# Output products, statistics and gates of both attentions one step sooner, gated tiles ahead of the last copies and additions, smaller weight pieces

## Chip, cores and metric

The kernel runs on the 8 cores of one Trainium2 chip. Each core takes 2 of the 16 sequences, with all weights, and nothing is exchanged between cores. The metric is the device time of one execution in microseconds: that of the slowest core.

## What is computed

x has the shape (16, 256, 128). Six sublayers follow one another, each on a layer norm of x, in float32:

```python
x = x + 0.5 * L0_ffn(norm(x))      # F0: 8 experts of 512, top 2 of a softmax, and one shared expert, relu squared
x = x + L0_attn(norm(x))           # A0: 16 heads of 64, each query sees the last 64 keys
x = x + 0.5 * L0_ffn(norm(x))      # F0
x = x + 0.5 * L1_ffn(norm(x))      # F1: 64 experts of 64, top 8 by affinity plus bias, sigmoid weights; shared expert; silu
x = x + L1_attn(norm(x))           # A1: 16 heads of 8 in 4 groups, window of 64, biases
x = x + 0.5 * L1_ffn(norm(x))      # F1
```

In F0 the token is scaled with its gate before the expert's first product (relu squared of g·x is g² times that of x, so the kernel uses the root of the gate). In F1 the gate multiplies the hidden values.

## The kernel before

Each core works on two items (its sequences, 256 tokens each). The phases are F0, A0, F0, F1, A1, F1, and in each phase item 0 comes before item 1. Every engine has its own program, written out by hand: its order within an engine is the order of the loops, and engines meet at semaphores that count finished steps. An engine that waits holds up everything that its program has behind the wait. `Signal.at(ph, it, k)` is the count at which step k of an item is done.

**Feed-forward.** An F0 item has 18 units of two 128-row chunks, an F1 item 17. In unit c TensorE does the up product, then the down product of unit c − 5 (`LAG`, at the start of an item that of the item before). A product of weights and tokens is three products of fp32r halves (`three`): a weight is split into hi (a copy, by GpSimd, `pieces_hi`) and lo (what is left, by VectorE, `pieces_lo` two units later). In F1 the down weights of the units in `WHOLE` (7 to 15) are used unsplit, from `w1d`, which lies where `w1hi` lies. Weights come in pieces of up to 768 columns through a ring of four stage buffers, whose DMAs SP's queue issues (`piece_in`). In F0 each pair of experts needs a gated copy of the tokens: `gated_x` on GpSimd (first expert) and ScalarE (second), `turn_xe` on TensorE, `xe_hi_of` on ScalarE, `xe_lo_of` on VectorE, then the pair's up products. In F1 the gates are turned (`turn_cw`), copied by ScalarE (`cwt_of`), written to HBM and read back as `spread` tiles for units 7 to 16; for units 1 to 6 TensorE spreads them (`cb`).

**Attention.** An item has 16 steps, one head each, and item 1 has 7 more to drain. In step u: scores of heads u and u + 1 on TensorE (even u), mask and maximum on VectorE (`mask_of`), exponentials on ScalarE (`exp_of`), the reciprocal of the sums of head u − 2 on VectorE (`rsum_of`), the normalization on GpSimd (`norm_of`), the turn of head u − 4 on TensorE (`turn_p`, line 1739), its copy `pt`, and in odd steps the products of heads u − 7 and u − 6 (`pv_of_two`, line 1762). ScalarE copies finished head groups (`o_out`, line 979).

While item 1 of an attention runs, the output product of item 0 is done (`y_part`, line 1705, from step `y_step`, in `y_steps` parts), VectorE adds it to x (`y_of`, line 1308, step `y_step + y_steps`), and the next feed-forward's item 0 is prepared at fixed steps: statistics (`A_STATS`, VectorE, until line 1053), rstd (`A_RSTD`, GpSimd, line 676), xn (`A_XN`, VectorE, line 1058), turn and hi (`A_XT`, TensorE line 1391 and ScalarE line 777), lo (`A_XT`, VectorE, line 1064), route (`A_ROUTE`, TensorE, line 1412), then the gate operations of `GATE_DVE` (VectorE; 9 for F0, 15 for F1), `GATE_ACT` (ScalarE) and `GATE_SQRT` (GpSimd), and the first up products (`A_UPS`). Within a step VectorE's order is mask, reciprocal, pt, `y_of`, statistics, xn, lo, gates; GpSimd's is rstd, root, normalization; TensorE's is scores, turn, products of two heads, route, turn of xn, jobs, output product, up product. The output product of item 1 comes in the first units of the next phase (`Y_UNITS`), its addition in unit `Y_ADD`.

Of the kernel before, what the change touches and what calls it, by code (L numbers as in the profile page):

```python
# [12 lines left out]
ALU = mybir.AluOpType  # L13
# [8 lines left out]
P = 128  # L22
# [121 lines left out]
class Attention:  # L144
# [49 lines left out]

A0 = Attention("A0", 2, DH0, 3, 9, 5, [
    (0, "QK", 4, 0), (1, "QK", 5, 0), (2, "QK", 6, 0), (3, "QK", 7, 0), (7, "V", 2, 0), (8, "V", 3, 0),
    (9, "QK", 0, 1), (10, "QK", 1, 1), (12, "QK", 2, 1), (13, "QK", 3, 1), (14, "V", 0, 1), (15, "V", 1, 1)])
A1 = Attention("A1", 4, DH1, 2, 10, 6, [
    (0, "QK", 2, 0), (3, "QK", 3, 0), (8, "QK", 0, 1), (9, "V", 0, 1), (12, "QK", 1, 1), (15, "V", 1, 1)],
# [19 lines left out]

A_STATS, A_RSTD, A_XN, A_XT, A_ROUTE = 12, 12, 14, 16, 17  # L220
A_UPS = {"A0": (18, 20), "A1": (18, 20, 21)}
A_ACTS = (20, 22)


GATE_ACT = {("F0", "F0"): 12, ("F0", "F1"): 12, ("F1", "F1"): 12, ("A0", "F0"): 18, ("A1", "F1"): 17}
GATE_SQRT = {("F0", "F0"): 13, ("A0", "F0"): 19}
GATE_DVE = {
# [5 lines left out]
}  # L233
# [36 lines left out]
def build(nc, x_in, w0_in, w0d_in, router_in, wqkv_in, wout_in, w1_in, bias1_in, const_in, sel_in,  # L270
          wa1_in, bqk1_in, wo1_in, brow1_in, rows_dram, out):
    with ExitStack() as ctx:
# [274 lines left out]
        def flat(t):  # L547
            return t[:].rearrange("p c k -> p (c k)")
# [5 lines left out]
        PA0 = add_pieces(wqkv_in, wqkv_hi[:], wqkv_lo[:], even(3 * HEADS * DH0), lambda n: (0, 1, 3 + 3 * n))  # L554
        P1 = add_pieces(w1_in, flat(w1hi), flat(w1lo), even(NC1 * 256),
                        lambda n: (2, (3 + 5 * n // 2) // NU0, (3 + 5 * n // 2) % NU0))
        PA1 = add_pieces(wa1_in, wa1_hi[:], wa1_lo[:], even(1024 + P), lambda n: (3, 0, 8 + 4 * n))
# [19 lines left out]
        def _(sp):  # L577
            xv = x_in.rearrange("b (u p) d -> p (b u) d", p=P)
            ov = out.rearrange("b (u p) d -> p (b u) d", p=P)
            def piece_in(i):  # L580
                dram, _, _, n = pieces[i]
                if i >= STAGES:

                    sp.wait_ge(w_lo, i - STAGES + 1)
                sp.dma_start(stage[:, i % STAGES, 0:n], dram).then_inc(dma_stage[i % STAGES], 16)

# [28 lines left out]

            sp.wait_ge(w_lo, P1[1])
            for c in WHOLE:
# [36 lines left out]
        def _(pool):  # L654
# [3 lines left out]
            def pieces_hi(ph, it, step):  # L658

                for i in piece_at.get((ph, it, step), ()):  # L660
                    if i in BY_ACT:
                        continue
                    _, hi, _, n = pieces[i]
                    pool.wait_ge(dma_stage[i % STAGES], 16 * (i // STAGES + 1))
                    if i in range(*P1):

                        pool.wait_ge(y_done.sem, y_done.at(2, 0, 0))
                    if i == PA1[0]:

                        pool.wait_ge(down_done.sem, down_done.at(3, 0, 0))  # L670
                    nc.gpsimd.tensor_scalar(hi, stage[:, i % STAGES, 0:n], 1.0, 1.0, ALU.mult, ALU.mult).then_inc(w_hi, 1)

# [100 lines left out]
        def _(act):  # L773
# [108 lines left out]
            def piece_hi(i):  # L882
                _, hi, _, n = pieces[i]
                act.wait_ge(dma_stage[i % STAGES], 16 * (i // STAGES + 1))
                nc.scalar.activation(hi, stage[:, i % STAGES, 0:n], ACT.Copy).then_inc(w_hi_by_act, 1)

# [17 lines left out]
            def f1_item(ph, it):  # L904
                for c in range(NU1):
                    if is_ffn(preceding(ph, it)) or c >= len(A_ACTS):
                        act_of(ph, it, c, ACT.Silu)
                    if c == (0 if is_ffn(preceding(ph, it)) else 1):
                        cwt_of(ph, it)
# [72 lines left out]
            def attention_item(ph, it):  # L982
# [4 lines left out]
                for u in steps(it):  # L987
# [7 lines left out]
                    if u == GATE_ACT.get(route_kind(ph, nxt)):  # L995
                        gate_act_of(*nxt)
                    out_of = late(u, O_LAG, ph, it)
                    if out_of and (out_of[1] + 1) % a.group == 0:
                        o_out(ph, a, out_of[0], out_of[1] // a.group)
                    if (ph, it, u) == (1, 1, HEADS + O_LAG - 1):  # L1000
                        gated_x(ph + 1, 0, 0)
                    if it and u in A_ACTS:
# [21 lines left out]
        def _(dve):  # L1024
# [351 lines left out]
        def _(pe):  # L1376
# [239 lines left out]
            def f1_item(ph, it):  # L1616
# [4 lines left out]
                for c in range(NU1):  # L1621
# [289 lines left out]
```

## Time and profile before

| | |
|---|---|
| runs | 411.78, 388.42, 389.56 us; median 389.56 |
| profiled execution | 388.82 us, span of its slowest core 386.9 us, 1.9 us around it |
| TensorE (PE) busy | 365.2 us, 94% of the span |
| weight loads (PEld) | 316.5 us, 82% |
| ScalarE (ACT) | 269.7 us, 70% |
| VectorE (DVE) | 231.5 us, 60% |
| GpSimd (POOL) | 123.5 us, 32% |
| chain that ended last | PE 67%, DVE 11%, issue 11%, ACT 7%, POOL 4% |

The first F0 takes up to about 78 us of the span, A0 to 143, F0 to 206, F1 to 270, A1 to 325, the last F1 the rest. A row of waits names the line that waited, who released it, the sum, the number and the longest wait in us. A row of the timeline gives start and duration, and in brackets how long the engine had been idle and who ended that. Matmuls are pipelined and overlap in these rows. PEclk is the granted clock of TensorE as a share of 2.4 GHz, 0.5 is 1.2 GHz.

### The profile page before, as it was taken

To read this page: it belongs to the slowest core of one execution; us is meant where nothing else is said; L and a number is where in the kernel's file an instruction comes from. 1 tells how busy PE (TensorE), PEld (TensorE's weight loads), DVE (VectorE), ACT (ScalarE), POOL (GpSimd) and SP (SyncE) were. 2 spreads that over 40 slices of the span, in tenths; PEclk is the share of its full clock that TensorE was granted. 3 is DMA by queue.
4 is the path that set the end of the run, shared out by engine and by line. 5 is a ranking of instruction groups with operands and counts; after the bars stand their busy time and mean duration, and the time that the engine had idled before them with its cause. 6 is when DMAs were issued, how large, how long until landed. Compare 5 with 4: busy or idle time off the path is not lost.

```text
span 386.9 us, 8008 instructions; the slowest of 8 cores (384.7 to 386.9 us)
## 1 busy us (share of the span) xinstructions
PE 365.2 (94%) x2674; PEld 316.5 (82%) x2674; DVE 231.5 (60%) x795; ACT 269.7 (70%) x667; POOL 123.5 (32%) x233
## 2 busy tenths in 40 slices
PE   8899999999999888999999999999799979999996
PEld 6799989977777568998999988998576656999995
DVE  4644433266556634375565986954958865876852
ACT  3797887587776566889788665654859957665641
POOL 2743430134344443357312400210648740110100
PEclk9999999999999999999999999999779999999999
DMA  7974022000000000334024621630000000540630
GB/s 161 321 206 125 0 83 83 1 1 3 2 1 2 3 0 11 107 90 122 22 63 122 167 81 56 143 84 1 0 2 3 2 1 3 160 118 14 185 95 15
DMA packets 16811, 25.70 MB, mean 66 GB/s; under 512 B 2209, under 2 KB 7970, under 8 KB 16770
## 3 DMA queue, kind: packets, MB, share of 16 engines
q1 hardware_dynamic: 16770, 25.19, 23.7%
q8 instruction: 22, 0.36, 0.4%
q14 instruction: 19, 0.16, 0.1%
HBM read 24.66 MB, written 0.52 MB: 65 GB/s over the span
## 4 chain that ended last, share of the span: by engine, by line
PE 67%; DVE 11%; issue 11%; ACT 7%; POOL 4%; DVEq 0%; ACTq 0%; POOLq 0%
PE bank L1379 10%; PE bank L1507 10%; PE bank L1380 9%; PE bank L1381 9%; PE bank L1509 6%; PE bank L1739 4%; PE bank L1762 3%; PE bank L1705 3%; PE bank L1728 2%; ACT probs L938 2%; DVE masked L1279 2%; PE bank L1730 2%; PE bank L1386 2%; PE bank L1612 1%; DVE h L1247 1%
## 5 line engine op out<-in xcount | busy, mean ns | idle before, releaser
L835 ACT ACTIVATE r_f<-bank 128x512 f32<-128x512 f32 (+1 forms) x140 | 81.8, 586 | 41.3 <-PE bank L1381 38.9
L938 ACT ACTIVATE probs<-masked,negmax 128x128 f32<-128x128 f32 (+1 forms) x128 | 53.6, 421 | 20.5 <-DVE negmax L1279 19.9
L758 POOL TENSOR_SCALAR probs<-probs,rsums 128x128 f32<-128x128 f32 (+1 forms) x128 | 51.2, 414 | 44.8 <-DVE rsums L1293 44.4
L1279 DVE CUSTOM_DVE_ANT_0 masked<-bank,consts 128x128 f32<-128x128 f32 (+1 forms) x128 | 36.0, 318 | 38.3 <-PE bank L1730 37.6
L1507 PE MATMUL bank<-h,w0d 128*128 128x256 f32 x224 | 57.8, 380 | 1.0 <-ACT acc_sb L785 1.0
L1379 PE MATMUL bank<-xehi,w0hi 128*128 128x256 f32 x128 | 44.6, 348 | 2.1 <-DVE xelo L1184 2.1
L1379 PE MATMUL bank<-xthi,w1hi 128*128 128x256 f32 x132 | 43.2, 327 | 0.0
L1191 DVE TENSOR_TENSOR hlo<-h_f,hhi 128x512 fp32r<-128x512 f32 (+1 forms) x44 | 30.7, 699 | 19.0 <-POOL hhi L704 16.9
L1507 PEld LDWEIGHTS bank<-h,w0d 128*128 128x128 f32 x224 | 38.4, 190 | 4.2 <-ACT h L849 1.3
L1380 PE MATMUL bank<-xtlo,w1hi 128*128 128x256 f32 x132 | 37.3, 282 | 0.0
L1381 PE MATMUL bank<-xthi,w1lo 128*128 128x256 f32 x132 | 37.2, 282 | 0.0
L676 POOL TENSOR_TENSOR rstd<-var,nhalf 128x2 f32<-128x2 f32 x12 | 10.5, 872 | 81.5 <-DVE var L1053 81.4
L849 ACT ACTIVATE h<-r_f 128x512 f32<-128x512 f32 x56 | 35.3, 632 | 1.3
L1509 PE MATMUL bank<-h,w1d 128*128 128x256 f32 x144 | 36.1, 380 | 0.0
L1380 PE MATMUL bank<-xelo,w0hi 128*128 128x256 f32 x128 | 36.1, 282 | 0.0
L1381 PE MATMUL bank<-xehi,w0lo 128*128 128x256 f32 x128 | 36.0, 281 | 0.0
L1739 PE MATMUL bank<-consts,probs 128*128 128x128 f32 x192 | 33.1, 293 | 2.7 <-ACT pt L927 1.2
L1247 DVE TENSOR_TENSOR h<-spread,r_f 128x512 f32<-128x512 f32 x36 | 26.0, 740 | 14.2 <-ACT r_f L835 14.1
L857 ACT ACTIVATE hhi<-h_f 128x512 fp32r<-128x512 f32 (+1 forms) x32 | 19.3, 604 | 16.2 <-DVE h_f L1250 9.2
L1739 PEld LDWEIGHTS bank<-consts,probs 128*128 128x128 f32 x192 | 21.6, 146 | 9.9 <-POOL probs L758 4.2
L1379 PEld LDWEIGHTS bank<-xehi,w0hi 128*128 128x128 f32 x128 | 24.2, 189 | 3.8 <-DVE xelo L1184 1.9
L1509 PEld LDWEIGHTS bank<-h,w1d 128*128 128x128 f32 x144 | 25.2, 190 | 2.4
(172 smaller groups left out, 926.9 us busy)
## 6 DMA issues: line engine op xcount, KB each, us to landing
spread<-rows SPq DMA_DIRECT2D x40, 256.0 KB, 5.0
stage<-in_w SPq DMA_DIRECT2D x16, 384.0 KB, 3.2
w0d<-in_w0d SPq DMA_DIRECT2D x4, 384.0 KB, 8.1
stage<-in_wqkv SPq DMA_DIRECT2D x4, 384.0 KB, 4.2
w1d<-in_w SPq DMA_DIRECT2D x9, 128.0 KB, 3.9
wout<-in_wout SPq DMA_DIRECT2D x1, 512.0 KB, 5.4
stage<-in_w0d SPq DMA_DIRECT2D x1, 384.0 KB, 5.7
sel<-in_sel SPq DMA_DIRECT2D x1, 384.0 KB, 8.2
```

Source lines behind the costliest of these rows:

```text
L758: ins = nc.gpsimd.tensor_scalar(p, p, rsums[:, u % PR, t:t + 1], 1.0, ALU.mult, ALU.mult)
L835: nc.scalar.activation(r_f[:, g % RR, 0:n], bank[g % UPB][:, 0:n], func).then_inc(act_made.by(g), 1)
L849: nc.scalar.activation(h, r_f[:, g % RR, :], ACT.Square).then_inc(h_made.by(g), 1)
L938: ins = nc.scalar.activation(dst, src, ACT.Exp, bias=negmax[:, u % PR, t:t + 1], scale=-1.0, accum_out=sums[:, u % PR, t:t + 1])
L1191: nc.vector.tensor_tensor(hlo[:, g % RING, 0:n], h_f[:, g % HR, 0:n], hhi[:, g % RING, 0:n].bitcast(F32), ALU.subtract).then_inc(lo_made.b ...
L1279: ins = nc.vector.tensor_tensor_reduce(out=MASKEDS[a.kind][:, u % MASKED_BUFS, cols], in0=bank[u % 2][:, cols], in1=mask[:, cols], scale=- ...
L1379: nc.tensor.matmul(o, whi, vhi, start=start, stop=False)
L1380: nc.tensor.matmul(o, whi, vlo, start=False, stop=False)
L1381: return nc.tensor.matmul(o, wlo, vhi, start=False, stop=stop)
L1507: mm = nc.tensor.matmul(acc_of(it), w0d[:, ch, :], h0[:, s % RING, cols], start=start, stop=stop)
L1509: mm = nc.tensor.matmul(acc_of(it), w1d[:, ch, P:2 * P], h0[:, s % RING, cols], start=start, stop=stop)
L1739: mm = nc.tensor.transpose(bank[2 + u % 2][:, c * P:(c + 1) * P], PROBS[PHASES[ph]][:, u % PR, c * P:(c + 1) * P], ident)
```

## The change

The output product of item 0 starts one step sooner in both attentions (`y_step`, the fifth argument of `Attention`), and with it its addition. Statistics, xn, turn, lo, route and all gate steps move one step forward; `A_RSTD` and `A_UPS` stay. At the end of A0 ScalarE makes the first gated tile before it copies the last heads, and in the first units of the second F0 VectorE makes the tile's low part before the addition of A0's item 1. `turn_cw` and `cwt_of` come in unit 0 after F0 or an attention (unit 1 before, after an attention) and in unit 1 after F1 (unit 0 before). Of the chunks of units 7 to 15 in F1 only the up half is split, in pieces of six chunks: 9 pieces instead of 11, of the same 384 KB at most, every third unit. The DMA of `w1d` waits on SP for the end of A0's output product instead of the last low part.

```diff
-A0 = Attention("A0", 2, DH0, 3, 9, 5, [
+A0 = Attention("A0", 2, DH0, 3, 8, 5, [
-A1 = Attention("A1", 4, DH1, 2, 10, 6, [
+A1 = Attention("A1", 4, DH1, 2, 9, 6, [
-A_STATS, A_RSTD, A_XN, A_XT, A_ROUTE = 12, 12, 14, 16, 17
+A_STATS, A_RSTD, A_XN, A_XT, A_ROUTE = 11, 12, 13, 15, 16
-GATE_ACT = {("F0", "F0"): 12, ("F0", "F1"): 12, ("F1", "F1"): 12, ("A0", "F0"): 18, ("A1", "F1"): 17}
-GATE_SQRT = {("F0", "F0"): 13, ("A0", "F0"): 19}
+GATE_ACT = {("F0", "F0"): 12, ("F0", "F1"): 12, ("F1", "F1"): 12, ("A0", "F0"): 17, ("A1", "F1"): 16}
+GATE_SQRT = {("F0", "F0"): 13, ("A0", "F0"): 18}
-    ("A0", "F0"): {17: (1, 2), 18: (3, 4, 5), 19: (6, 7, 8), 20: (9,)},
-    ("A1", "F1"): {17: (1, 2, 3, 4), 18: (5, 6, 7, 8), 19: (9, 10, 11), 20: (12, 13, 14, 15)},
+    ("A0", "F0"): {16: (1, 2), 17: (3, 4, 5), 18: (6, 7, 8), 19: (9,)},
+    ("A1", "F1"): {16: (1, 2, 3, 4), 17: (5, 6, 7, 8), 18: (9, 10, 11), 19: (12, 13, 14, 15)},
...
-        P1 = add_pieces(w1_in, flat(w1hi), flat(w1lo), even(NC1 * 256),
-                        lambda n: (2, (3 + 5 * n // 2) // NU0, (3 + 5 * n // 2) % NU0))
+        def add_chunks(first, last, k):
+            for a in range(first, last, PIECE // k):
+                b = min(a + PIECE // k, last)
+                at_unit = 3 + 3 * (len(pieces) - PA0[1])
+                piece_at.setdefault((2, at_unit // NU0, at_unit % NU0), []).append(len(pieces))
+                pieces.append((w1_chunks[:, a:b, 0:k], w1hi[:, a:b, 0:k], w1lo[:, a:b, 0:k], (b - a) * k))
+        add_chunks(0, 2 * WHOLE[0] - 1, 256)
+        add_chunks(2 * WHOLE[0] - 1, 2 * WHOLE[-1] + 1, P)
+        add_chunks(2 * WHOLE[-1] + 1, NC1, 256)
...
-            sp.wait_ge(w_lo, P1[1])
+            sp.wait_ge(y_done.sem, y_done.at(2, 0, 0))
             for c in WHOLE:
                 sp.dma_start(w1d[:, 2 * c - 1:2 * c + 1, P:2 * P],
...
@@ ScalarE, f1_item; the condition of turn_cw on TensorE changes likewise @@
-                    if c == (0 if is_ffn(preceding(ph, it)) else 1):
+                    if c == (1 if PHASES[preceding(ph, it)[0]] == "F1" else 0):
                         cwt_of(ph, it)
...
@@ ScalarE, attention_item @@
+                    if (ph, it, u) == (1, 1, HEADS + O_LAG - 1):
+                        gated_x(ph + 1, 0, 0)
                     out_of = late(u, O_LAG, ph, it)
                     if out_of and (out_of[1] + 1) % a.group == 0:
                         o_out(ph, a, out_of[0], out_of[1] // a.group)
-                    if (ph, it, u) == (1, 1, HEADS + O_LAG - 1):
-                        gated_x(ph + 1, 0, 0)
...
@@ VectorE, f0_item @@
                     pieces_lo(ph, it, c)
+                    if (ph, it, c) == (2, 0, 1):
+                        xe_lo_of(ph, it, TURN_XE[0])
                     prepare(ph, it, c)
-                    if c - 1 in TURN_XE:
+                    if c - 1 in TURN_XE and (ph, it, c) != (2, 0, 1):
                         xe_lo_of(ph, it, TURN_XE[c - 1])
```

## Rows read from the trace of the kernel before

**Rows 1.** Cores: span of each, and mean granted TensorE clock.

```profile
core 0: 386.9 us, clock 0.987
...
core 2: 384.7 us, clock 0.994
```

**Rows 2.** TensorE's waits, 110 to 180 us: line, releaser, us in total, times, longest.

```profile
PE bank L1728 <- DVE negmax L1279: 1.7, 2, 1.5
PE bank L1379 <- DVE xelo L1184: 1.5, 2, 1.1
PE bank L1434 <- POOL xe L693: 1.3, 1, 1.3
```

**Rows 3.** Timeline, A0's end: start us, us, engine, line, operation, [idle before <- releaser].

```profile
129.84 0.41 DVE L1308 TENSOR_TENSOR x<-bank,x 128x256 f32<-128x256 f32 x1
...
131.09 0.17 DVE L1053 TENSOR_SCALAR var<-mv 128x2 f32<-128x2 f32 x1
...
131.70 0.16 DVE L1293 RECIPROCAL rsums<-sums 128x2 f32<-128x2 f32 x1
...
132.69 0.70 POOL L676 TENSOR_TENSOR rstd<-var,nhalf 128x2 f32<-128x2 f32 x1
...
135.75 0.36 ACT L777 ACTIVATE xthi<-bank 128x256 fp32r<-128x256 f32 x1
...
135.88 0.55 PE L1739 MATMUL bank<-consts,probs 128*128 128x128 f32 x3 [0.73 <-POOL probs L758]
...
136.15 0.42 DVE L1064 TENSOR_TENSOR xtlo<-bank,xthi 128x256 fp32r<-128x256 f32 x1 [0.21 <-ACT xthi L777]
...
137.16 0.28 PE L1412 MATMUL bank<-router,xthi 128*128 128x16 f32 x1
...
140.87 0.17 DVE L1118 TENSOR_TENSOR gate<-g_p,g_s 128x16 f32<-128x16 f32 x1 [0.82 <-POOL g_s L681]
...
148.37 0.39 PE L1379 MATMUL bank<-xehi,w0hi 128*128 128x256 f32 x1 [1.12 <-DVE xelo L1184]
```

**Rows 4.** TensorE's waits, 310 to 335 us (A1's end, start of F1).

```profile
PE bank L1739 <- ACT pt L927: 1.2, 1, 1.2
PE bank L1728 <- DVE negmax L1279: 1.0, 1, 1.0
PE bank L1612 <- ACT cwt L803: 1.0, 1, 1.0
```

**Rows 5.** Timeline, A1's end and the start of F1.

```profile
318.88 0.52 PE L1739 MATMUL bank<-consts,probs 128*128 128x128 f32 x3 [1.22 <-ACT pt L927]
...
319.04 0.42 DVE L1064 TENSOR_TENSOR xtlo<-bank,xthi 128x256 fp32r<-128x256 f32 x1 [1.00 <-ACT xthi L777]
...
320.10 0.33 PE L1412 MATMUL bank<-router,xthi 128*128 128x128 f32 x1
...
322.49 0.29 DVE L1150 TENSOR_TENSOR e_rep<-e_b,e_rep 128x128 f32<-128x128 f32 x1
...
329.75 0.38 PE L1379 MATMUL bank<-xthi,w1hi 128*128 128x256 f32 x1
```

**Rows 6.** Timeline, second F0, one up product.

```profile
177.12 0.38 PE L1379 MATMUL bank<-xehi,w0hi 128*128 128x256 f32 x1 [0.38 <-DVE xelo L1184]
```

**Rows 7.** TensorE's waits, 212 to 242 us.

```profile
PE bank L1441 <- DVE e_rep L1173: 0.5, 1, 0.5
```

**Rows 8.** 4 us stretches, core 0: length, busy PE, PEld, DVE, ACT, POOL; PEclk, DMA, GB/s.

```profile
130.00:134.00 4.00, 2.46 (x26) 1.71 (x24) 3.46 (x19) 1.93 (x9) 2.26 (x6) 1.00 0.00 0
272.00:276.00 4.00, 2.23 (x17) 1.48 (x15) 3.93 (x22) 3.66 (x17) 3.18 (x7) 0.97 0.00 0
316.00:320.00 4.00, 2.67 (x25) 1.54 (x24) 2.53 (x12) 3.17 (x13) 2.73 (x9) 1.00 0.00 0
```

**Rows 9.** The stretch of the low clock, cores 0 and 2, same columns.

```profile
275.00:287.00 12.00, 10.31 (x56) 7.15 (x57) 7.70 (x41) 7.74 (x31) 6.43 (x15) 0.57 0.01 1
...
275.00:287.00 12.00, 9.91 (x75) 6.78 (x75) 9.72 (x52) 9.19 (x38) 7.62 (x18) 0.86 0.01 1
```

More of the change, by code:

```diff
@@ L554, in build, with staged @@
         PA0 = add_pieces(wqkv_in, wqkv_hi[:], wqkv_lo[:], even(3 * HEADS * DH0), lambda n: (0, 1, 3 + 3 * n))
-        P1 = add_pieces(w1_in, flat(w1hi), flat(w1lo), even(NC1 * 256),
-                        lambda n: (2, (3 + 5 * n // 2) // NU0, (3 + 5 * n // 2) % NU0))
+        w1_chunks = w1_in.rearrange("p (c k) -> p c k", k=256)
+        def add_chunks(first, last, k):
[7 more added lines that the diff above has]
+        add_chunks(2 * WHOLE[-1] + 1, NC1, 256)
+        P1 = PA0[1], len(pieces)
+        def staged(i):
+            dram, _, _, n = pieces[i]
+            part = stage[:, i % STAGES, 0:n]
+            return part.rearrange("p (c k) -> p c k", c=dram.shape[1]) if i in range(*P1) else part
         PA1 = add_pieces(wa1_in, wa1_hi[:], wa1_lo[:], even(1024 + P), lambda n: (3, 0, 8 + 4 * n))
@@ L584, in piece_in @@
                     sp.wait_ge(w_lo, i - STAGES + 1)
-                sp.dma_start(stage[:, i % STAGES, 0:n], dram).then_inc(dma_stage[i % STAGES], 16)
+                sp.dma_start(staged(i), dram).then_inc(dma_stage[i % STAGES], 16)
             sp.dma_start(x[:, 0:BT, :], xv[:, 0:BT, :]).then_inc(dma_x[0], 16)
@@ L670, in pieces_hi @@
                         pool.wait_ge(down_done.sem, down_done.at(3, 0, 0))
-                    nc.gpsimd.tensor_scalar(hi, stage[:, i % STAGES, 0:n], 1.0, 1.0, ALU.mult, ALU.mult).then_inc(w_hi, 1)
+                    nc.gpsimd.tensor_scalar(hi, staged(i), 1.0, 1.0, ALU.mult, ALU.mult).then_inc(w_hi, 1)
             def rstd_of(ph, it):
@@ L884, in piece_hi @@
                 act.wait_ge(dma_stage[i % STAGES], 16 * (i // STAGES + 1))
-                nc.scalar.activation(hi, stage[:, i % STAGES, 0:n], ACT.Copy).then_inc(w_hi_by_act, 1)
+                nc.scalar.activation(hi, staged(i), ACT.Copy).then_inc(w_hi_by_act, 1)
             def f0_item(ph, it):
@@ L1032, in piece_lo @@
                 dve.wait_ge(*hi_split(i))
-                nc.vector.tensor_tensor(lo, stage[:, i % STAGES, 0:n], hi.bitcast(F32), ALU.subtract).then_inc(w_lo, 1)
+                nc.vector.tensor_tensor(lo, staged(i), hi.bitcast(F32), ALU.subtract).then_inc(w_lo, 1)
             def stats_of(ph, it, step):
@@ L1626, in f1_item @@
                     last_y(ph, it, c)
-                    if c == (0 if is_ffn(prv) else 1):
+                    if c == (1 if PHASES[prv[0]] == "F1" else 0):
                         turn_cw(ph, it)
```

## Prediction

> **What bounds the kernel now.** I read the spans of the cores first: the slowest, core 0, takes 386.9 us, core 2 takes 384.7 us [rows 1]. TensorE is the bound: the page has it busy for 94% of the span, and the feed-forward stages run without a listed wait of more than half a microsecond. What a faster order can win lies in the places where TensorE waits, so the list of TensorE's waits comes next. At the end of A0 and the start of the next F0 it waits 1.7 us for VectorE's score maxima, 1.3 us for the first gated tile and, of the 1.5 us put down to the gated tile's low part, 1.1 us at one place [rows 2]. At the end of A1 and the start of the last F1 it waits 1.2, 1.0 and 1.0 us [rows 4]. These are the stretches that the change touches. The longest wait of each line together: 1.5 + 1.3 + 1.1 and 1.2 + 1.0 + 1.0 = 7.1 us. If all of it went and nothing came instead, the profiled execution of 388.82 us would become 381.7.
>
> The order inside these tails comes from the timeline. In A0 [rows 3] VectorE adds the output product to x (129.84), makes the variance (until 131.26), and only then the mask of head 13. GpSimd's rstd runs from 132.69 to 133.39, behind the normalization of head 11, which itself waits for the reciprocal that VectorE issues at 131.70. xn follows rstd in step 14, then come ScalarE's xthi at 135.75 (directly behind the exponentials of head 15), VectorE's xtlo at 136.15, TensorE's route at 137.16 and the last gate operation at 140.87. While xtlo is not ready, TensorE turns head 13 (135.88) and does the products of heads 10 and 11.
>
> **The change part by part.**
>
> *A0, statistics one step sooner.* Product, addition and variance move from VectorE's step 12 to step 11. The three take 131.26 − 129.84 = 1.42 us, and they no longer stand in front of mask 13, for which TensorE waited 1.5 us [rows 2, 3]. Part of the 1.42 falls into time in which VectorE waited for scores; I estimate that mask 13 comes 0.8 us sooner. But A_RSTD stays at 12, and rstd stays queued behind the normalization of head 11. Its release is the reciprocal of head 11, which VectorE issues in step 13. From that reciprocal to the end of rstd it takes 133.39 − 131.70 = 1.69 us [rows 3]. xn was in step 14, where mask 14 and a copy of pt filled that time; now it stands in step 13, and only one copy of 384 columns lies before it (about 0.55 us, from xthi's 0.36 us for 256 columns). So VectorE, which runs in order, stands still for about 1.1 us at xn, with masks 14 and 15 queued behind it. The 0.8 won is lost again: exponentials 15, xthi and xtlo come when they came before, within 0.3 us.
>
> *A0, route one step sooner.* xthi is behind the exponentials of head 15 in either order, so route can't start before xtlo ends at 136.57: about 136.7 against 137.16. Now it stands in TensorE's queue ahead of turning head 13 and the products of heads 10 and 11, which take 137.16 − 135.88 = 1.28 us [rows 3]. They filled the wait before; now they follow it. Behind VectorE's xtlo the reciprocal of head 14 and a copy of pt are queued too, but the normalization that they release is needed only after route.
>
> *A0 to F0, gated tile ahead of the copy, low part ahead of the addition.* Both waits go: the gates end 141.04 − 137.16 = 3.9 us after route begins [rows 3], the gated tile needs about 0.7 us more, and TensorE now has 1.28 us more to do after route, so that it comes for the tile when it is there. The cover of the low part is the output product itself; without it 1.1 us would be back. From route to the first gated up product it took 148.37 − 137.16 = 11.21 us, of which 1.3 and 1.1 were waits; 8.8 remain. After: 136.7 + 1.3 + 8.8 + 0.15 (the copy of the last heads, which the output product now waits for) = 146.95, that is 1.4 us sooner. Ends of this term: nothing gained, if the copy holds the product for its whole length of some 0.6 us and route is 0.5 us late, and 2.6 us, if the wait for maxima goes as well.
>
> *A1, the same with a larger gate.* The stall at xn is the same. VectorE has less slack here, I estimate xtlo 0.3 us later than its end of 319.46, route at 320.0 against 320.10 [rows 5]. The turn of head 13 and the products behind it, 320.10 − 318.88 = 1.22 us, follow route instead of filling its wait. And GATE_DVE puts four gate operations into step 16, in front of the reciprocal of head 15 (step 17). In the profile the fourth ends at 322.78 [rows 5]; the reciprocal and the normalization, 132.69 − 131.70 = 1.0 us in A0 [rows 3], then release the turn of head 15 at 323.8 to 323.9, where TensorE would arrive at 322.3 (320.0, route about 0.5, the 1.2, one more turn and half a unit 0.6): a new wait of about 1.5 us, with all later products of A1 and the first F1 units behind it. In exchange the wait for cwt (1.0 us, rows 4) goes, because turn_cw is one unit sooner and the output product covers ScalarE's two copies. From route to the fourth up product of F1 it was 329.75 − 320.10 = 9.65 us, 8.65 without that wait. After: 320.0 + 8.65 + 1.2 + 1.5 = 331.3, which is 1.5 us later. Ends: 1.0 us gained (only the wait for cwt goes) and 2.5 us lost.
>
> *turn_cw one unit later from F1 to F1.* TensorE's wait there is 0.5 us at the start of (3, 1) [rows 7]. ScalarE's copies then come a little before they are needed, so between 0 and 0.5 us is won; I take 0.2. The rows that the spread transfers read leave half a unit later, and they are needed five units on.
>
> *Smaller weight pieces.* 11 pieces become 9, and three pieces' worth of splitting goes from GpSimd and VectorE. TensorE saw these engines once in that stage, 0.38 us before an up product [rows 6]. Nearly all of the splitting was hidden behind TensorE, so I take 0.2, between 0 and 0.4. The strided pieces have shorter runs and land later; a piece is read several units after it is issued, and that covers it. w1d may be issued sooner, but it was not waited for. SP passes y_done early, and nothing waits behind it.
>
> *Sum of the order:* −1.4 + 1.5 − 0.2 − 0.2 = −0.3, so 388.5 us.
>
> *The granted clock.* It falls once in the profile, at the start of A1. In 275 to 287 us core 0 has a mean clock of 0.57 and core 2 of 0.86 [rows 9]: 12 × 0.43 = 5.2 and 12 × 0.14 = 1.7 us of work lost to the lower level, 1.2 instead of 2.4 GHz. Their spans differ by 2.2 us for these 3.5 [rows 1], so 0.63 us of time for each us lost. Just before it core 0's TensorE stood in waits for maxima and was busy for 2.23 us of 272 to 276; in the tails of A0 and A1 it was busy for 2.46 us of 130 to 134 and 2.67 us of 316 to 320, and the clock stayed at 2.4 GHz [rows 8]. With the new order TensorE has in A1, in about 4 us between the products of heads 8 and 9 and route, only the two turns of xn (0.4) and one of a head (0.5): 0.9 us, less than in the stretch ahead of the fall. In A0 it is about 1.8 us in the like stretch. So I count a fall at the end of A1 as likelier than not, and in A0 as possible on some cores. Price of one fall: 1.7 × 0.63 = 1.1 to 5.2 × 0.63 = 3.3 us. I take 2.2 us for both tails together: 388.5 + 2.2 = 390.7 us.
>
> The Trainium skill speaks against the change here as well: TensorE: Matmul & The Clock Gate, section "HAM oscillation — how this bites in real kernels", says that waits between bursts of matmuls drop the gate to half rate, and that this is paid each time. The trace agrees with it at the start of A1, where the fall follows waits between short bursts; by that rule the sum is 390.7 us or more, without it 388.5 us.
>
> **The rivals.**
> *No further fall of the clock.* The waits lie apart, with turns and products between them, and the tails of A0 and A1 have waits of over a microsecond in the profile too, at 2.4 GHz [rows 2, 4, 8]. Then 388.5 us.
> *It does what it says.* The gates really come a step sooner and no new wait appears: the waits of 1.3, 1.1 and 1.0 us go [rows 2, 4], 3.4 together, 385.4 us. For it: these three waits are real, and turn_cw, gated_x and xe_lo do leave them. Against it: xthi follows the exponentials of head 15 whatever the step is called, and rstd stays where it was.
> *Slower.* One mechanism: the clock falls in both tails and stays down as long as on core 0 at A1's start. Each then costs 3.3 to 5.2 us [rows 9]; 388.5 + 6.6 = 395.1 us, and with the full loss 398.9. It decides from 4.5 us per tail upwards. Against it: on core 2 the same fall lasted a third as long, and the work after route is dense.
>
> **How the numbers follow.** The forecast (order and one short fall) gets 0.47, no further fall 0.25, as intended 0.13, both tails long 0.10, and 0.05 for something that I don't see. The predicted time is the forecast's, 390.7 us. The sum starts from the profiled execution, 388.82 us, which lies 0.74 us under the median of the runs shown, 389.56 us. The range goes from 386.0 to 394.5 us: it holds the first two cases with their ends and part of the others. About 2% is what a measurement of this kernel can tell from no change, 381.8 and 397.4 us around the median. Faster than that needs all the waits of both tails: 0.03. Slower needs the long falls at their full price: 0.04. Within 2%: 0.93.
>
> **What the profile after would show.** A wait of VectorE at xn for rstd of about 1.1 us in both tails; route of A0 at 136 to 137 us and of A1 no sooner than before relative to the exponentials; the turn of head 13 behind route; no wait for the gated tile, for its low part, or for cwt; in A1 a wait at the turn of head 15 for the normalization. The mean clock of the cores under 0.987 to 0.994, with a second fall near 320 us. Wrong would be: xn without a wait; route a whole step sooner; clock means as before, which leaves 388.5.

## Result and the profile after

The changed kernel takes 391.29 us (median of 9 runs, lowest 390.40), the kernel before, run beside it on the same chip, 388.70. The ratio of the two is 1.0067, with an interval of 1.0056 to 1.0078. So the change makes the kernel 0.7% slower, within the 2% named in the prediction. The profiled execution took 391.49 us, 2.67 more than the 388.82 of the one before. Medians here are over all executions, while ratios leave out those in which one die ran slower at a lower clock (one of each kernel here, 435.02 and 411.78 us), and so does the time given for e8_order, whose other execution took 407.24 us.

TensorE's busy time on the page rises from 365.2 to 369.9 us for the same number of matmuls; VectorE has 2.8 and GpSimd 5.5 us less to do. The page of the changed kernel, its slowest core, part 1 and the clock row of part 2 (one digit per fortieth of the span):

```profile
PE 369.9 (95%) x2674; PEld 319.7 (82%) x2674; DVE 228.7 (59%) x793; ACT 269.4 (69%) x667; POOL 118.0 (30%) x231
...
PEclk9999999999999969999999999999689997999999
```

There are now three stretches under 9, called falls (of the clock) below: one at the end of A0, the known one at the start of A1, and one at the end of A1. The cores, to be set beside [rows 1]:

```profile
core 0: 388.7 us, clock 0.973
...
core 3: 386.3 us, clock 0.982
...
core 7: 389.6 us, clock 0.967
```

The same columns for core 7 in 4 us stretches (PEclk is the third number from the end), to be set beside [rows 8]:

```profile
130.00:134.00 4.00, 2.89 (x26) 1.88 (x24) 2.89 (x17) 2.13 (x10) 2.46 (x6) 1.00 0.02 4
134.00:138.00 4.00, 2.34 (x12) 1.78 (x14) 2.31 (x12) 1.69 (x8) 1.64 (x5) 0.70 0.00 0
138.00:142.00 4.00, 4.00 (x20) 3.10 (x20) 1.50 (x11) 1.58 (x4) 2.79 (x7) 0.50 0.00 0
...
316.00:320.00 4.00, 1.16 (x10) 0.57 (x6) 2.14 (x15) 3.44 (x12) 1.54 (x4) 0.99 0.00 0
320.00:324.00 4.00, 4.00 (x20) 2.80 (x21) 3.08 (x14) 1.43 (x3) 1.52 (x4) 0.50 0.00 0
```

In both tails the clock falls to 1.2 GHz just behind a stretch in which TensorE had little to do, and the dense work after route then runs at half speed. The waits of TensorE on that core, from 110 to 180 us and from 310 to 335 us, to be set beside [rows 2, 4]:

```profile
PE bank L1431 <- DVE xtlo L1081: 1.5, 1, 1.5
PE bank L1758 <- POOL probs L775: 0.8, 1, 0.8
PE bank L1747 <- DVE negmax L1298: 0.6, 2, 0.5
PE bank L1724 <- ACT ot L996: 0.2, 1, 0.2
...
PE bank L1431 <- DVE xtlo L1081: 1.9, 1, 1.9
PE bank L1758 <- POOL probs L775: 0.9, 1, 0.9
```

The waits for maxima of 1.5 and 1.0 us, for the gated tile, its low part and cwt are gone or small. In their place stand a wait for xtlo at route (1.5 and 1.9 us; line 1431, 1412 before) and one at the turn of head 12 (0.8 and 0.9). The timeline of A0's end, to be set beside [rows 3]:

```profile
131.32 0.70 POOL L693 TENSOR_TENSOR rstd<-var,nhalf 128x2 f32<-128x2 f32 x1
132.06 0.60 DVE L1075 TENSOR_SCALAR xn<-x,mv,rstd 128x128 f32<-128x128 f32 x2 [1.11 <-POOL rstd L693]
...
135.33 0.36 ACT L794 ACTIVATE xthi<-bank 128x256 fp32r<-128x256 f32 x1
135.72 0.42 DVE L1081 TENSOR_TENSOR xtlo<-bank,xthi 128x256 fp32r<-128x256 f32 x1 [1.03 <-ACT xthi L794]
136.20 0.38 PE L1431 MATMUL bank<-router,xthi 128*128 128x16 f32 x1 [1.51 <-DVE xtlo L1081]
...
144.77 0.66 PE L1453 MATMUL bank<-consts,xe 128*128 128x128 f32 x4
...
149.22 0.36 PE L1398 MATMUL bank<-xehi,w0hi 128*128 128x256 f32 x1
```

VectorE stands at xn for 1.11 us (1.26 in A1), route comes at 136.20, the gated tile and its low part are there when TensorE comes. But from route to the first gated up product (148.37 before) it takes 13.02 us; before it was 11.21.

**Two stretches as a measure.** The spans mix the order of the work with the clock, and so does every total. Two stretches of each core's timeline separate them: the A0 stretch, from TensorE's scores of heads 8 and 9 of item 1 to ScalarE's copy of the accumulator in the F0 behind it, and the A1 stretch, the same from A1 to F1. Their ends on core 0 of the kernel before and core 7 of the changed one, A0 stretch first (a timeline of TensorE and ScalarE):

```profile
118.60 0.49 PE L1728 MATMUL bank<-qk 64*128 64x128 f32 x4
182.82 0.36 ACT L785 ACTIVATE acc_sb<-bank 128x256 f32<-128x256 f32 x1
304.60 0.32 PE L1728 MATMUL bank<-qk 32*128 32x128 f32 x2
360.86 0.37 ACT L785 ACTIVATE acc_sb<-bank 128x256 f32<-128x256 f32 x1
```

```profile
118.50 0.49 PE L1747 MATMUL bank<-qk 64*128 64x128 f32 x4
183.02 0.37 ACT L802 ACTIVATE acc_sb<-bank 128x256 f32<-128x256 f32 x1
304.63 0.32 PE L1747 MATMUL bank<-qk 32*128 32x128 f32 x2
363.57 0.37 ACT L802 ACTIVATE acc_sb<-bank 128x256 f32<-128x256 f32 x1
```

182.82 − 118.60 = 64.22 and 360.86 − 304.60 = 56.26 us before, 64.52 and 58.94 after. From the second end of A0's stretch to the start of A1's the two differ by 0.2 us (121.78 and 121.61), and behind A1's stretch by nothing. "Full clock" below means a granted clock of 1.00 from 128 to 150 us for A0 and from 308 to 330 us for A1; the numbers in brackets are cores of the profiled execution.

| kernel | median us | A0, full clock | A0, with a fall | A1, full clock | A1, with a fall |
|---|---|---|---|---|---|
| before | 388.7 | 64.20–64.25 (8) | – | 56.25–56.30 (8) | – |
| changed | 391.29 | – | 63.23–64.78 (8) | – | 57.65–59.33 (8) |
| e1_steps | 395.92 | 64.63, 64.66 (2) | 66.14–67.49 (6) | 58.68 (1) | 58.90–60.85 (7) |
| e2_rest | 385.75 | 61.26–61.30 (8) | – | 56.20–56.23 (6) | 56.28, 56.31 (2) |
| e3_rstd | 388.31 | 60.85 (2) | 62.39–63.98 (6) | 56.65–56.70 (4) | 56.88–58.90 (4) |
| e4_warm | 386.67 | 61.67–61.71 (8) | – | 57.21–57.23 (8) | – |
| e5_a0 | 386.83 | 60.84–60.88 (4) | 62.40–63.96 (4) | 56.20–56.23 (5) | 56.29–56.36 (3) |
| e6_start | 386.87 | 60.84–60.86 (4) | 62.39–64.02 (4) | 56.22, 56.23 (4) | 56.26–56.46 (4) |
| e7_chain | 387.13 | 60.98–61.02 (7) | 62.53 (1) | 56.27, 56.28 (3) | 56.72–57.05 (5) |
| e8_order | 386.34 | 61.90–61.95 (8) | – | 56.25–56.28 (8) | – |
| e9_keep | 383.63 | 61.25–61.31 (8) | – | 56.18–56.22 (7) | 56.24 (1) |
| e10_gates | 384.78 | 61.66–61.72 (8) | – | 55.84–55.88 (8) | – |
| e11_keep_a0 | 382.99 | 60.84–60.89 (8) | – | 56.20–56.22 (6) | 56.25, 56.47 (2) |
| e12_all | 382.17 | 60.84–60.89 (8) | – | 55.29–55.32 (8) | – |

At full clock a stretch repeats within 0.06 us over the cores, so differences of 0.3 us can be read off one profile. (e10_gates is a single execution.)

### The profile page after: what moved, and what is told of

The parts are those of the page before. It is cut to its first block, busy times and chain, and to the rows that moved or that the text cites. A ratio compares the mean times of both kernels' runs of the same rounds, so it can differ in the third digit from the quotient of the medians.

```text
span 389.6 us, 8001 instructions; the slowest of 8 cores (386.3 to 389.6 us)
## 1 busy us (share of the span) xinstructions
PE 369.9 (95%) x2674; PEld 319.7 (82%) x2674; DVE 228.7 (59%) x793; ACT 269.4 (69%) x667; POOL 118.0 (30%) x231
## 4 chain that ended last, share of the span: by engine, by line
PE 77%; DVE 9%; ACT 7%; issue 5%; POOL 2%; ACTq 0%; DVEq 0%; POOLq 0%
PE bank L1526 13%; PE bank L1398 12%; PE bank L1399 11%; PE bank L1400 11%; PE bank L1528 7%; PE bank L1758 5%; PE bank L1781 4%; PE bank L1724 3%; ACT probs L955 2%; PE bank L1747 2%; DVE masked L1298 2%; PE bank L1405 2%; PE bank L1749 2%; PE bank L1783 2%; PE bank L1453 1%
## 5 line engine op out<-in xcount | busy, mean ns | idle before, releaser
L1208 DVE TENSOR_TENSOR hlo<-h_f,hhi 128x512 fp32r<-128x512 f32 (+1 forms) x44 | 29.9, 679 | 20.6 <-POOL hhi L721 18.5
L1758 PE MATMUL bank<-consts,probs 128*128 128x128 f32 x192 | 35.0, 306 | 2.8 <-POOL probs L775 2.2
L693 POOL TENSOR_TENSOR rstd<-var,nhalf 128x2 f32<-128x2 f32 x12 | 9.2, 768 | 79.8 <-DVE var L1070 79.7
L1758 PEld LDWEIGHTS bank<-consts,probs 128*128 128x128 f32 x192 | 22.9, 152 | 10.0 <-issue 4.8
L1308 DVE COPY pt<-bank 128x384 f32<-128x384 f32 x49 | 26.4, 538 | 2.2 <-PE bank L1758 2.1
```

What stands on the lines that cost most here:

```text
L1208: nc.vector.tensor_tensor(hlo[:, g % RING, 0:n], h_f[:, g % HR, 0:n], hhi[:, g % RING, 0:n].bitcast(F32), ALU.subtract).then_inc(lo_made.b ...
L1758: mm = nc.tensor.transpose(bank[2 + u % 2][:, c * P:(c + 1) * P], PROBS[PHASES[ph]][:, u % PR, c * P:(c + 1) * P], ident)
```

## Experiments

**The two halves of the change.** e1_steps is the kernel before with the step moves alone, e2_rest the changed kernel without them:

```diff
# e1_steps against the kernel before; e2_rest undoes the same lines in the changed kernel
-A0 = Attention("A0", 2, DH0, 3, 9, 5, [
+A0 = Attention("A0", 2, DH0, 3, 8, 5, [
-A1 = Attention("A1", 4, DH1, 2, 10, 6, [
+A1 = Attention("A1", 4, DH1, 2, 9, 6, [
-A_STATS, A_RSTD, A_XN, A_XT, A_ROUTE = 12, 12, 14, 16, 17
+A_STATS, A_RSTD, A_XN, A_XT, A_ROUTE = 11, 12, 13, 15, 16
...
```

> The kernel before with the step moves alone (y_step, A_STATS, A_XN, A_XT, A_ROUTE and the three gate tables); gated tile, low part, turn_cw and pieces as before. By the prediction: A0 -0.45 (route 0.5 us sooner, the wait for the low part of 1.1 us stays), A1 +2.5 (the wait for cwt stays), clock +2.2, so 388.7 + 4.2 = 392.9 us, clock means of the slowest cores near 0.98. Theory B, read from the cores of the changed kernel (those at a mean clock of 0.991 take 383.5 us, those at 0.973 take 388.3): the moves are nearly neutral in order at an equal clock, and put falls of the clock of 4 to 6 us into the slowest core: 392 to 394 us, clock means 0.967 to 0.982, and cores near 0.99, if there are any, at 385 to 386 us. Rival C, the moves are what loses by their order alone: cores near 0.99 at 388 us or more.

> The changed kernel with the step moves undone (all gate tables, y_step and A_ steps as before); gated tile ahead of the copy, low part ahead of the addition, turn_cw one unit moved and the smaller pieces stay. By the prediction's terms: -1.1 (low part), +0.15 (copy that the product waits for), -1.0 (cwt), -0.4 (turn_cw from F1 to F1, pieces): 388.7 - 2.35 = 386.3 us at clock means as before (0.987 to 0.994). Rival: these waits are given back to the next one in the row, since the gates are not sooner: 388.0 to 388.7 us.

e1_steps takes 395.92 us, a ratio of 1.0175 (1.0155 to 1.0196); e2_rest 385.75, a ratio of 0.9928 (0.9900 to 0.9956). The half without the step moves wins 0.7%; the step moves lose more than that. At full clock the moves alone cost 0.4 us in A0 and 2.4 in A1 (table; the prediction's terms gave −0.45 and +2.5), and a fall adds 1.5 to 2.8 in A0 and 0.2 to 2.2 in A1. Theory B is wrong on the order of the moves alone: the core at a mean clock of 0.991 takes 387.8 us, two more than cores of the kernel before at that clock (385.9 in the profiled execution's core 3), near rival C's 388. Together with the reordering the moves cost as much in A0 and less in A1, as e4_warm shows below. The falls came as B said, on six cores in A0 and seven in A1.

The waits of e2_rest's slowest core, 110 to 180 and 310 to 336 us, show where its gain comes from:

```profile
PE bank L1747 <- DVE negmax L1298: 1.7, 2, 1.5
PE bank L1758 <- POOL probs L775: 0.7, 1, 0.7
PE bank L1453 <- POOL xe L710: 0.2, 1, 0.2
...
PE bank L1747 <- DVE negmax L1298: 1.3, 1, 1.3
PE bank L1460 <- DVE e_rep L1190: 1.0, 1, 1.0
```

The wait for the gated tile falls from 1.3 to 0.2 us although the gates come no sooner: most of it had been ScalarE's half of the tile, queued behind the copy of the last heads. In the kernel before, core 0, the wait is put down to GpSimd, but its four operations were done at 142.55, and ScalarE's two, behind the copy, only at 142.95:

```profile
141.14 1.41 POOL L693 TENSOR_SCALAR xe<-xn,gate 128x128 f32<-128x128 f32 x4 [0.31 <-DVE gate L1118]
...
141.78 0.60 ACT L979 ACTIVATE ot<-bank 128x512 f32<-128x512 f32 x1 [1.55 <-PE bank L1764]
142.27 0.68 ACT L813 ACTIVATE xe<-xn,gate 128x128 f32<-128x128 f32 x2
...
143.05 0.63 PE L1434 MATMUL bank<-consts,xe 128*128 128x128 f32 x4 [1.34 <-POOL xe L693]
```

The low part is not waited for at all in e2_rest. In A1 nothing is won (56.2 against 56.26): one unit sooner turn_cw meets gates that aren't there and waits 1.0 us for them, as long as the wait for cwt had been. That part of the change pays only together with sooner gates.

**Order and pieces apart.** e8_order is the kernel before with the two reorderings of A0 and F0 alone:

```diff
+                    if (ph, it, u) == (1, 1, HEADS + O_LAG - 1):
+                        gated_x(ph + 1, 0, 0)
                     out_of = late(u, O_LAG, ph, it)
...
+                    if (ph, it, c) == (2, 0, 1):
+                        xe_lo_of(ph, it, TURN_XE[0])
                     prepare(ph, it, c)
```

> The kernel before with the first gated tile ahead of the copy of the last heads and the low part ahead of the addition, nothing else (steps, pieces, turn_cw as before). With the steps undone but pieces and turn_cw changed too, the stretch from the scores of heads 8 and 9 in A0 to the copy of the accumulator in the next F0 was 2.95 us shorter than before (61.3 against 64.2). By the prediction's terms the order alone takes 1.1 (low part) less 0.15, and the first gated tile still waits for the gates: 63.2 us in that stretch, and the pieces would have brought the rest. Rival: the order brings nearly all: 61.3 to 61.7 us.

386.34 us. The A0 stretch is 61.90 to 61.95 us, 2.3 less than before and near the rival's 61.3 to 61.7; with the pieces (e2_rest) it is 61.28. So the order brings 2.3 us and the smaller pieces, with the changed wait of w1d's DMA, 0.63; of that, the wait for xelo that stands in this profile and no longer in e2_rest's is 0.4:

```profile
PE bank L1381 <- DVE xelo L1184: 0.4, 1, 0.4
```

**rstd one step sooner.**

```diff
-A_STATS, A_RSTD, A_XN, A_XT, A_ROUTE = 11, 12, 13, 15, 16
+A_STATS, A_RSTD, A_XN, A_XT, A_ROUTE = 11, 11, 13, 15, 16
```

> The changed kernel with A_RSTD 11 instead of 12: rstd goes ahead of the normalization of head 11 on GpSimd. Theory A (the stall of VectorE at xn of 1.1 to 1.3 us is what starves TensorE): the wait at xn goes, masks 14 and 15 come about 1 us sooner, TensorE's waits for route (1.5 and 1.9) shrink by about 1 us each, clock means rise to 0.98 or more on the slowest core: 388 to 389.5 us. Rival: xthi stays bound by the exponentials of head 15, the wait only moves to the turn of head 12 or route, the clock falls as often: 390.5 to 391.5 us.

388.31 us, 0.999 of the kernel before (0.9978 to 1.0002), 3 us less than the changed kernel. Both theories hold a part. VectorE no longer waits at xn, and the stretches at full clock are 0.85 (A0, against e4_warm) and 0.55 us (A1) shorter. But xthi stays behind the exponentials of head 15 and route waits as long as before. Timeline of core 0, end of A0 (the last exponentials of head 15, xthi, xtlo, route):

```profile
133.67 0.44 ACT L955 ACTIVATE probs<-masked,negmax 128x192 f32<-128x192 f32 x1
...
134.11 0.36 ACT L794 ACTIVATE xthi<-bank 128x256 fp32r<-128x256 f32 x1
134.51 0.42 DVE L1081 TENSOR_TENSOR xtlo<-bank,xthi 128x256 fp32r<-128x256 f32 x1 [1.02 <-ACT xthi L794]
134.99 0.28 PE L1431 MATMUL bank<-router,xthi 128*128 128x16 f32 x1 [1.50 <-DVE xtlo L1081]
```

The clock still falls in A0 on six of the eight cores and in A1 on four.

**The clock held up.** e4_warm is the changed kernel with extra products into bank 7, which is free there. Nothing reads them.

```diff
                     if turned:
+                        if it and u == A_XT + 1:
+                            pe.wait_ge(x_added.sem, x_added.at(ph, 0, 1))
+                            keep_warm(7)
                         turn_p(ph, *turned)
...
                     if it and u == A_ROUTE:
+                        keep_warm(13 if a is A0 else 16)
                         route(*nxt)
```

> The changed kernel with extra products into a free bank, whose result nothing reads, where TensorE waits in both tails: 7 ahead of the turn of head 12, and 13 (A0) or 16 (A1) ahead of route, at an estimated 0.11 us each at 2.4 GHz. They do none of the kernel's work and only keep TensorE running. Theory B (order -2.3 at an equal clock, falls +5): no fall in the tails, clock means 0.985 to 0.994, 385.5 to 387 us. By the prediction (order -0.3, clock +2.2): 388.5 us at clock means of 0.987 to 0.994. Rival: the falls are not due to the idle time there, clock means stay at 0.967 to 0.982: 391 to 392 us.

386.67 us, a ratio of 0.9944 (0.9925 to 0.9963): 4.6 us less than the changed kernel, with more work for TensorE. No core has a fall in the tails, and route isn't later: on core 0 it comes 17.68 us after the scores of heads 8 and 9, 17.69 on core 3 of the changed kernel, which has its fall behind route; in A1 it is 15.30 and 15.29 us (core 0 of each). TensorE in A0's tail, core 0:

```profile
132.82 0.93 PE L1405 MATMUL bank<-warm 128*128 128x256 bf16 x7
133.78 0.55 PE L1758 MATMUL bank<-consts,probs 128*128 128x128 f32 x3
134.16 1.58 PE L1405 MATMUL bank<-warm 128*128 128x256 bf16 x13
135.82 0.28 PE L1431 MATMUL bank<-router,xthi 128*128 128x16 f32 x1
```

So the falls follow from TensorE's idle time ahead of route, and they cost the changed kernel its gain. With e4_warm the order of the change can be read at full clock: A0 61.70 against 64.22, A1 57.22 against 56.26. Against e2_rest the step moves still cost 0.4 us in A0 (61.70 against 61.28), as they did alone, and 1.0 in A1 (57.22 against 56.2) instead of 2.4.

**The gates ahead of the last reciprocal.** e10_gates is e4_warm with A1's first four gate operations one step later:

```diff
-    ("A1", "F1"): {16: (1, 2, 3, 4), 17: (5, 6, 7, 8), 18: (9, 10, 11), 19: (12, 13, 14, 15)},
+    ("A1", "F1"): {17: (1, 2, 3, 4, 5, 6, 7, 8), 18: (9, 10, 11), 19: (12, 13, 14, 15)},
```

> The changed kernel with the extra products in both tails (386.67 us), and in A1 the first four gate operations of VectorE in step 17 instead of 16, so that they come behind the reciprocal of head 15. The prediction: gates ahead of that reciprocal make TensorE wait at the turn of head 15 (1.15 us in the run with the extra products), then this wait goes and the stretch from the scores of heads 8 and 9 in A1 to the accumulator's copy in F1 falls from 57.2 to about 56.2 us, if the gates are still there when turn_cw comes. Rival: the wait only moves, to the gates at turn_cw or to another normalization, and the stretch stays at 57 us.

384.78 us in one execution. The turn of head 15 in e4_warm and in e10_gates (core 0 each):

```profile
318.12 0.55 PE L1758 MATMUL bank<-consts,probs 128*128 128x128 f32 x3 [1.15 <-POOL probs L775]
```

```profile
317.33 0.49 PE L1758 MATMUL bank<-consts,probs 128*128 128x128 f32 x3
```

The wait is gone and no other of its length takes its place: the A1 stretch falls from 57.22 to 55.86 us, more than the wait itself. With the gates behind the reciprocal A1's move gains 0.4 us on the kernel before instead of losing 1.0.

**A0's move alone, and the whole chain sooner.** e5_a0 is the changed kernel with A1's steps undone and A0's rstd in step 11. e7_chain moves the turn of xn, xthi and xtlo too:

```diff
# e7_chain
-A_STATS, A_RSTD, A_XN, A_XT, A_ROUTE = 11, 12, 13, 15, 16
+A_STATS, A_RSTD, A_XN, A_XT, A_ROUTE = 11, 11, 13, 14, 15
# e5_a0: one value per attention
+A_STATS, A_RSTD, A_XN, A_XT, A_ROUTE = {"A0": 11, "A1": 12}, {"A0": 11, "A1": 12}, {"A0": 13, "A1": 14}, {"A0": 15, "A1": 16}, {"A0": 16, "A1": 17}
```

> The changed kernel with A1's steps undone (y_step 10, statistics, rstd, xn, turn, route and gates of A1 as before) and A0's moved, with A0's rstd in step 11. From the run with rstd one step sooner: from the scores of heads 8 and 9 in A0 to the copy of the accumulator in the next F0 it took 60.85 us on a core without a fall of the clock (64.2 before, 61.3 with the steps undone) and 62.4 on one with a fall; from the like scores in A1 to the F1 after it 56.2 with the steps undone. If the two tails are independent: 388.8 - 3.4 - 0.3 = 385.1 us on cores without a fall in A0, 386.6 with one on the slowest. If A0's move is what costs the clock: 387 us or more, clock means of 0.975 to 0.982.

> The changed kernel with rstd in step 11, the turn of xn, xthi and xtlo in step 14 and route in step 15, in both attentions (gates stay). ScalarE then copies xthi ahead of the exponentials of head 15. Theory A (xthi is held by the exponentials of head 15 whatever its step is called): TensorE's waits for xtlo of 1.5 and 1.9 us go, the tails have no long wait, the clock falls on fewer cores: 385.5 to 387.5 us. Rival: the exponentials, sums and normalizations of heads 14 and 15 come later by xthi and by the wait for it, TensorE waits at their turns instead, and the time stays with that of rstd in step 11 alone (388.3).

e5_a0: 386.83 us, 0.9952 (0.9939 to 0.9965). The tails are independent: A1 is that of e2_rest, A0 that of e3_rstd, with a fall on four cores. Two cores of one execution, core 7 with the fall, are 3.9 us apart; 3.1 of that lie in A0's stretch (60.88 and 63.96 us), the rest ahead of A1's:

```profile
core 0: 381.0 us, clock 0.995
...
core 7: 384.9 us, clock 0.982
```

e7_chain: 387.13 us, 0.9962 (0.9945 to 0.9979). xthi now comes ahead of the exponentials of head 15, and route waits 0.98 us in A0 and 1.05 in A1 instead of 1.5 and 1.9. Only one core falls in A0. But TensorE waits 0.4 to 0.9 us at the turns behind it, five cores fall in A1, and at full clock nothing is won on e3_rstd in A0 (61.0 against 60.85) and 0.4 us in A1 (56.27 against 56.67). It is the rival's picture in the order and theory A's in the clock of A0.

**The start of A1.** That fall is in the kernel before as well. e6_start is e5_a0 with extra products into bank 4, 4 and 15 ahead of two pairs of scores (steps 2 and 4 of the diff); e9_keep puts more of them into e2_rest; e11_keep_a0 has these and 13 ahead of A0's route on e5_a0:

```diff
# e9_keep
+                    if a is A1 and it == 0 and u in (2, 4, 6):
+                        c = max(c for c in range(1, BY_PE + 1) if gate_bank(ph - 1, 1, c) == 4)
+                        pe.wait_ge(*h_made.at(slot(ph - 1, 1, c)))
+                        keep_warm({2: 4, 4: 15, 6: 9}[u], 4)
...
                     if u == (a.xt_step if it == 0 else A_XT):
+                        if a is A1 and it == 0:
+                            keep_warm(5, 4)
                         turn_xn(*nxt, job_bank(ph, a, it + 1, "XT", 0))
```

> The kernel of the run beside it (A0 moved with rstd in step 11, A1's steps undone) with extra products into a free bank, whose result nothing reads, at the start of A1: 4 ahead of the scores of heads 2 and 3 and 15 ahead of those of heads 4 and 5 of item 0. They do none of the kernel's work. If the fall at the start of A1, which the kernel before has too, is due to TensorE's idle time there and costs what the regression over cores says (about 2.8 us for 0.01 of mean clock): clock means up to 0.99 to 1.00, 382 to 384 us. If the fall stays: 385 to 387 us, as beside it.

> The kernel with the steps undone (the run that took 385.75 us) with extra products into a free bank at the start of A1, whose result nothing reads: 4, 15 and 9 ahead of the scores of heads 2, 4 and 6 of item 0, and 5 ahead of the turn of xn. In the earlier run with 4 and 15 alone, the cores whose clock did not fall had a mean of 0.999 and 380.3 us; the others fell later, behind a wait of 1.06 us for maxima and one of 0.5 us for xn that the extra products did not reach. If the fall follows those waits: means of 0.99 to 1.00 on all cores, 382 to 383.5 us. If the fall depends on more than these waits: 384 to 386 us.

> The same extra products at the start of A1, with A0's steps moved and its rstd in step 11 (A1's undone), and 13 extra products ahead of route in A0. In A0 the move was worth 0.4 us from the scores of heads 8 and 9 to the accumulator's copy, where the clock did not fall (60.9 against 61.3). If the extra products hold the clock there: 0.4 us below the run beside it, 381.5 to 383.5 us. If A0's clock falls all the same: 384 us or more, cores at 0.98.

e6_start: 386.87 us, no better than e5_a0. Its slowest core shows why: the fall only came later, behind two waits that the extra products didn't reach.

```profile
276.52 0.33 PE L1747 MATMUL bank<-qk 32*128 32x128 f32 x2 [1.06 <-DVE negmax L1298]
...
277.95 0.41 PE L1410 MATMUL bank<-consts,xn 128*128 128x128 f32 x2 [0.49 <-DVE xn L1075]
278.19 0.49 PE L1758 MATMUL bank<-consts,probs 128*128 128x128 f32 x3
...
280.56 0.90 PE L1758 MATMUL bank<-consts,probs 128*128 128x128 f32 x3
```

The same turn takes 0.49 us at 278 and 0.90 at 280. With these waits filled, e9_keep takes 383.63 us, 0.9877 (0.9862 to 0.9892), just above the range that was expected, and e11_keep_a0 382.99, 0.9870 (0.9849 to 0.9890).

**All of it.** e12_all is the changed kernel, with its step moves, plus rstd in step 11, the gates of e10_gates and the extra products at the start of A1 and in both tails (3 instead of 7 ahead of the turn of head 12):

> The changed kernel with the three repairs together: rstd in step 11 in both attentions, A1's first four gate operations in step 17 behind the reciprocal of head 15, and extra products into a free bank, whose result nothing reads, at the start of A1 (4, 15, 9 and 5) and in both tails (3 ahead of the turn of head 12, 13 or 16 ahead of route). If the parts add up: A0 60.9 us from the scores of heads 8 and 9 to the accumulator's copy and A1 55.9, where the run with A0 moved alone had 60.9 and 56.2 at 382.99 us: 382.7 us, clock means of 0.99 to 1.00. Rival: a fall of the clock in A1's tail on some cores, 384 us or more.

382.17 us, 0.9845 (0.9830 to 0.9861), 6 us below the kernel before, the fastest of all. Its slowest core, core 5, takes 380.0 us at a mean clock of 0.999. Its page, part 1 and the clock row:

```profile
PE 367.4 (97%) x2742; PEld 320.1 (84%) x2742; DVE 228.7 (60%) x793; ACT 269.2 (71%) x667; POOL 119.2 (31%) x231
...
PEclk9999999999999999999999999999999999999999
```

## Why the prediction held in total and not in its terms

The time forecast was 390.7 us, the median is 391.29. That they lie within 0.6 us is luck: the order came out 1.6 us better than forecast, and the clock cost 2.3 us more.

| term | predicted | measured | from |
|---|---|---|---|
| A0's order | −1.4 | −1.89 | 61.70 − 64.22 = −2.52 without the pieces' −0.63 |
| A1's order | +1.5 | +0.96 | 57.22 − 56.26 |
| turn_cw, F1 to F1 | −0.2 | −0.31 | copies of the accumulator in the first F1: 29.56 us apart before, 29.25 after, on every core |
| smaller pieces | −0.2 | −0.63 | e2_rest against e8_order |
| sum of the order | −0.3 | −1.87 | |
| clock, both tails | +2.2 | +4.54 | core 7: 64.52 − 61.70 = 2.82 and 58.94 − 57.22 = 1.72 |
| all | +1.9 | +2.67 | profiled executions: +2.67 |

- *The stall at xn.* As forecast: 1.11 and 1.26 us, because rstd stayed where it was; e3_rstd takes it away.
- *A0's route.* The sum took it 0.46 us sooner, it comes 0.86 sooner (136.20 − 118.50 = 17.70 against 137.16 − 118.60 = 18.56). xtlo is 0.3 us sooner, which the text allowed ("within 0.3 us") and the sum left out. From route to the first gated up product the forecast was 10.25 us (8.8 + 1.3 + 0.15); with the clock held it is 146.04 − 135.82 = 10.22.
- *The gated tile.* The wait went, but not only for the reason given. The prediction took it for a wait for the gates, covered by the 1.28 us of work moved behind route. e2_rest and e8_order show it at 0.2 us without any move: the place in ScalarE's queue was most of it. That is why the reordering needs no step move.
- *A1.* The new wait at the turn of head 15 is there (1.15 us at full clock, 1.5 forecast), and e10_gates shows its cause. In the changed kernel itself it is mostly filled, as TensorE comes late to it at 1.2 GHz: 0.3 to 0.5 us on five cores, none on three.
- *cwt.* The wait for it went in A1 to F1 as forecast, but e2_rest shows that this depends on the gates; behind F1, where a new one of 0.2 to 0.3 us for cwt appears, the text said none.
- *The clock.* This is the step that failed in size. "I take 2.2 us for both tails together" was the low end of the price of two falls, with "in A0 as possible on some cores". All eight cores fall in A0 and all in A1. The price per us lost was about right: core 7's mean clock loses 389.6 × 0.033 = 12.9 us of work, core 0's before 386.9 × 0.013 = 5.0, so 7.8 more for 4.5 us, 0.58 per us (0.63 assumed). What was too small is the number of us lost: 3.5 assumed, 7.8 measured.
- *The rivals.* That no further fall comes fell at once. "As intended" (385.4 us) has the time of e2_rest (385.75) but not its way: there the gates come no sooner, and a wait for them takes the place of that for cwt. The long falls in both tails, at 3.3 us each (395.1 us), have the time of e1_steps (395.92), and again not its way: its moves cost 2.8 us at full clock by their order, and a fall adds no more than 2.8 us in A0 and 2.2 in A1.

The falls come behind waits of 0.8 and 1.5 us in A0 and of 0.9 and 1.9 in A1 with single turns between them, and vanish when these waits are filled (e4_warm). In the profiled executions the number of cores with a fall in A0 follows the waits at the turn of head 12 and at route: eight of eight with 0.8 and 1.5 us, six, four and four with the 1.5 alone (e3_rstd, e5_a0, e6_start), one with 1.0 (e7_chain), none with both filled. The Trainium skill, TensorE: Matmul & The Clock Gate, section "HAM oscillation — how this bites in real kernels", tells of a kernel in which each long wait for DMA between bursts of products put the gate at half rate again, so that the price was paid once per wait. The runs agree at three places that the clock falls behind waits: each has them and a fall, and lost the fall when they were filled. They don't bear out that every wait costs one: the kernel before has waits of 1.5 and 1.2 us in the same tails at 2.4 GHz [rows 2, 4].

What stays open: why a core has a long or a short fall at the same place. In one execution of the changed kernel A0's stretch is 63.23 us on core 3 and 64.52 on core 7, with the same waits ahead of route; and in e3_rstd cores 0 and 1 have the same waits in A0, and only core 1 has a fall.

## What to carry to other kernels

Where TensorE is the bound and waits lie close together, price a reordering twice: its order at full clock, and the granted clock behind it; a move that packs the waits of a tail into one place can lose more by the clock than it wins by the order. Compare stretches between two fixed instructions at a granted clock of 1.00, core by core, before spans; and try the change with the waits filled by products that nobody reads. When a chain is moved sooner, look for the link that stays behind and for what the others overtake: here rstd stayed behind (moving it won 0.85 us in A0 and 0.55 in A1 at full clock, and moving the links after it as well won nothing more in A0), and gate operations got ahead of a reciprocal that TensorE was waiting for.

## What the runs showed of the hardware

- Extra products of 128 × 256 in bf16 made the kernel faster: 20 in A0's tail and 23 in A1's brought the changed kernel from 391.29 to 386.67 us. Sixteen in a row took 1.91 us at a granted clock of 1.00, 0.12 each.
- Under one order, the length of a fall is not the same on all cores: against the 61.70 us of e4_warm, A0's stretch with a fall is 1.5 us longer on three cores of the changed kernel and 2.8 to 3.1 longer on five, with nothing between.
- A fall can cost next to nothing where another engine would have held TensorE up anyway: on core 7 of e2_rest the granted clock is 0.57 from 312 to 316 us, and A1's stretch takes 56.31 us against 56.20 to 56.23 on the cores without a fall, which wait 1.2 us for a copy of pt there.
- Across cores and executions of the changed kernel the span follows the mean clock: 383.0 to 383.9 us on the cores at 0.991, 388.0 to 389.4 at 0.973.
- Filling a part of the waits can move a fall instead of removing it (e6_start: behind the next wait of 1.06 us).
